# Zero-padded partial-row products and fewer TensorE waits in a fused conditioning and mixture-of-experts kernel

### What is the reference?

```python
def _fused_linear(x, W, qa, qb, scale, w):
    out = x @ W.T
    a = jnp.einsum('th,krh->tkr', x, qa)
    b = jnp.einsum('tkr,khr->tkh', a, qb)
    mix = jnp.einsum('tkh,tk->th', b, w)
    return out + scale[None, :] * mix
def expert(...):
    xe = x + w @ muW.T
    gate = silu(_fused_linear(xe, gW, gqa, gqb, gs, w))
    up = _fused_linear(xe, uW, uqa, uqb, us, w)
    return _fused_linear(gate * up, dW, dqa, dqb, ds, w)
```

### What does the change do?

Four edits go together. First, the product of 24 active rows at partitions 96 to 119 now takes rows 0 to 119 (`AROWS`): the rows of `A3` ahead of the 24 are set to zero once, so whatever finite data `Xg` holds there adds nothing. Second, the product of 64 rows (`Xu`, partitions 64 to 127) takes all 128 rows; for this the up tail's share of w @ muW.T moves from the `Xg` rows to the `Xu` rows, by other column ranges in `g_gate_up`. Third, since `adapters_in` now reads the `Xg` rows at partition 64, their load leaves `load_unit` and becomes `load_gate_rows`, behind a wait for `adapters_in` of the same unit; at the start it stands behind the store of chunk 6. Fourth, TensorE drops thirteen waits of a step which others imply. GpSimd sets three more pieces to zero, and the waits on zeros_ok go from 4 to 6, with a new one on TensorE.

```diff
+        AROWS = slice(0, APK.stop)
...
                 sp.dma_start(f32(Xu[n.p][0:3 * K, :]), packed).then_inc(pk_in[n.p], 16)
-                sp.dma_start(f32(Xg[n.p][KR:KR + 3 * K, :]), packed).then_inc(pk_in[n.p], 16)
...
+            def load_gate_rows(n):
+                part = packed_d[bass.ds(n.c * 3 * E + real(n.e) * K, K), :]
+                packed = bass.AP(part.tensor, part.offset, [[E * CH, 3], [CH, K], [1, CH]])
+                sp.wait_ge(a_mm[n.p], n.now)
+                sp.dma_start(f32(Xg[n.p][KR:KR + 3 * K, :]), packed).then_inc(pk_in[n.p], 16)
...
                     load_unit(cur)
                     load_unit(nxt)
                     store(NCH - 2)
+                    load_gate_rows(cur)
+                    load_gate_rows(nxt)
                     store(NCH - 1)
...
                     load_unit(nxt)
+                    load_gate_rows(nxt)
...
-                product(pa, [(A3[APK, n.w, :], Xg[n.p][APK, :])], first=False).then_inc(a_mm[n.p], 1)
+                product(pa, [(A3[AROWS, n.w, :], Xg[n.p][AROWS, :])], first=False).then_inc(a_mm[n.p], 1)
...
-                pe.wait_ge(hiA[n.p], n.now)
                 pe.wait_ge(loA[n.p], n.now)
-                pe.wait_ge(thiC[n.p], n.now)
                 pe.wait_ge(tloC[n.p], n.now)
-                pe.wait_ge(ad_sum[1 - n.p], n.last)
...
-                pe.wait_ge(mulC[1 - n.p], n.last)
                 product(pC[0:CW, :], from_h(n, XC, CW), last=False)
-                pe.wait_ge(vg_hi[n.p], n.now)
-                pe.wait_ge(vg_lo[n.p], n.now)
-                pe.wait_ge(xg_hi[n.p], n.now)
-                pe.wait_ge(vu_hi[n.p], n.now)
+                pe.wait_ge(xu_hi[n.p], n.now)
                 pe.wait_ge(vu_lo[n.p], n.now)
-                pe.wait_ge(xu_hi[n.p], n.now)
                 pe.wait_ge(pk_in[n.p], n.same * 32 + 32)
-                up = slice(KR, P)
...
-                    (w(n, 0, QUC, CW), Vu[n.p]), (w(n, 1, QUC, CW, up), Xu[n.p][up, :])],
+                    (w(n, 0, QUC, CW), Vu[n.p]), (w(n, 1, QUC, CW), Xu[n.p])],
...
-                pe.wait_ge(silA[1 - n.p], n.last)
...
-                pe.wait_ge(mulA[1 - n.p], n.last)
...
-                pe.wait_ge(hiC[n.p], n.now)
-                pe.wait_ge(loC[n.p], n.now)
-                pe.wait_ge(ad_hi[n.p], n.now)
                 pe.wait_ge(ad_lo[n.p], n.now)
...
                     pe.wait_ge(s_mul, 3 * NCH)
+                    pe.wait_ge(zeros_ok, 4)
                     adapters_in(cur, True)
...
-                g_rows(high, e, Wt[wp][:, 1, QGA:QGA + P + CW], slice(XGA, XGA + P + CW), g3g_ok, bank)
-                g_rows(low, e, Wt[wp][:, 1, QUB:QUB + P], slice(XUB, XUB + P), g3u_ok, bank)
+                g_rows(high, e, Wt[wp][:, 1, QGA:QGC + KR], slice(XGA, XC + KR), g3g_ok, bank)
+                g_rows(low, e, Wt[wp][:, 1, QUC + KR:QUB + P], slice(XC + KR, XUB + P), g3u_ok, bank)
...
+            pool.memset(f32(A3[0:APK.start, :, :]), 0.0)
...
                         pool.memset(f32(Xu[p][0:KR, :]), 0.0).then_inc(zeros_ok, 1)
+                    for p in (0, 1):
+                        pool.memset(f32(Xg[p][0:APK.start, :]), 0.0).then_inc(zeros_ok, 1)
```

More of the change, by code:

```diff
@@ L733, in _ @@
                     load_silu()
-                    act.wait_ge(zeros_ok, 4)
+                    act.wait_ge(zeros_ok, 6)
                     tail_silu(cur)
@@ L999, in _ @@
                 if prev is None:
-                    dve.wait_ge(zeros_ok, 4)
+                    dve.wait_ge(zeros_ok, 6)
                 with when(dve, t, (16,), more):
@@ L1125, in _ @@
             pool.memset(sC, 0.0).then_inc(zeros_ok, 1)
-            pool.wait_ge(zeros_ok, 4)
+            pool.wait_ge(zeros_ok, 6)
             for prev, cur, nxt, (t, j), more in steps(pool):
```

### What did one profiled run look like?

The page is one execution under the profiler, slowest core; times in us unless marked ns, Lnnn a source line. Parts: engine busy times, 40 slices in busy tenths (PEclk is TensorE's granted clock), DMA queues, the critical chain, the costliest instruction groups (busy, mean ns, idle before and its releaser), DMA issues.

```text
span 974.5 us, 15054 instructions
## 1 busy us (share of the span) xinstructions
PE 929.7 (95%) x3748; PEld 676.5 (69%) x3748; DVE 738.6 (76%) x1018; ACT 591.8 (61%) x940; POOL 392.2 (40%) x323
## 2 busy tenths in 40 slices
PE   4898999899999999999999999999999999999996
PEld 3676666577777777777777777777777777777774
DVE  6799897577777777777777777777777777777775
ACT  3666666566656665666666665666666666666663
POOL 4666764433333333333333333333333333332221
PEclk9999999999999999999999999999999999999999
DMA  6200112422232224222322232223222322212223
GB/s 218 92 22 22 39 28 69 134 77 67 70 129 64 67 67 130 67 66 67 130 67 66 66 121 69 66 72 118 68 69 73 118 67 67 75 58 67 74 84 142
DMA packets 39791, 78.77 MB, mean 81 GB/s; under 512 B 4640, under 2 KB 6048, under 8 KB 39776
## 3 DMA queue, kind: packets, MB, share of 16 engines
q1 hardware_dynamic: 39200, 78.43, 27.1%
q10 hardware_dynamic: 576, 0.17, 0.1%
HBM read 70.06 MB, written 8.52 MB: 81 GB/s over the span
## 4 chain that ended last, share of the span: by engine, by line
PE 71%; DVE 9%; issue 7%; ACT 6%; POOL 4%; DMA 1%; DVEq 0%; SPq 0%; POOLq 0%; ACTq 0%
PE ps L356 71%; ACT arena_r L580 3%; POOL arena_r L1092 1%; DVE arena_r L958 1%; POOL arena_r L1097 1%; ACT arena_f L580 1%; ACT L642 1%; ACT arena_f L615 1%; DVE arena_f L831 1%; POOL arena_f L1042 1%; DVE arena_f L780 1%; DVE arena_r L1018 1%; DVE arena_f L1007 1%; DVE arena_f L1016 1%; DVE arena_f L985 1%
## 5 line engine op out<-in xcount | busy, mean ns | idle before, releaser
L580 ACT ACTIVATE arena_r<-arena_f 64x512 fp32r<-64x512 f32 (+4 forms) x490 | 310.3, 636 | 188.4 <-DVE arena_f L1007 97.2
L356 PE MATMUL ps<-h_split,arena_r 128*128 (+3 forms) x1056 | 277.4, 402 | 2.7 <-DVE h_split L824 2.4
L1131 POOL TENSOR_TENSOR arena_f<-arena_f 128x512 f32<-128x512 f32 x64 | 83.2, 1300 | 439.7 <-ACT arena_f L725 439.7
L356 PE MATMUL ps<-arena_r 128*128 128x512 f32 (+3 forms) x880 | 236.3, 403 | 9.8 <-DVE arena_r L807 5.0
L356 PEld LDWEIGHTS ps<-h_split,arena_r 128*128 128x128 f32 (+1 forms) x1056 | 192.2, 186 | 60.0 <-issue 13.7
L356 PEld LDWEIGHTS ps<-arena_r 128*128 128x128 f32 (+3 forms) x880 | 163.2, 188 | 63.8 <-issue 20.4
L356 PE MATMUL ps<-h_split,W_even 128*128 (+3 forms) x768 | 206.3, 404 | 0.3 <-DVE a_packed L875 0.3
L356 PE MATMUL ps<-arena_r,W_even 128*128 128x512 f32 (+5 forms) x640 | 172.0, 401 | 0.0
L356 PEld LDWEIGHTS ps<-h_split,W_even 128*128 128x128 f32 (+1 forms) x768 | 139.9, 186 | 44.6 <-issue 11.2
L356 PEld LDWEIGHTS ps<-arena_r,W_even 128*128 128x128 f32 (+5 forms) x640 | 118.9, 186 | 41.6 <-issue 12.6
L580 ACT ACTIVATE arena_f<-ps 64x512 f32<-64x512 f32 (+2 forms) x96 | 55.3, 576 | 126.3 <-PE ps L356 112.9
(11 more groups left out here) (97 smaller groups left out, 856.3 us busy)
## 6 DMA issues: line engine op xcount, KB each, us to landing
arena_f<-soft_scratch SPq DMA_DIRECT2D x128, 256.0 KB, 3.5
arena_r<-packed_scratch SPq DMA_DIRECT2D x192, 48.0 KB
arena_f<-soft_scratch SPq DMA_DIRECT2D x64, 128.0 KB
raw<-in_raw SPq DMA_DIRECT2D x8, 996.0 KB, 5.0
y<-in_xT SPq DMA_DIRECT2D x8, 512.0 KB, 4.0
out_T<-y SPq DMA_DIRECT2D x8, 512.0 KB, 3.5
packed_scratch<-arena_r SPq DMA_DIRECT2D x24, 128.0 KB
scales<-in_scale SPq DMA_DIRECT2D x8, 368.0 KB, 3.7
```

What stands on the lines that cost most here:

```text
L356: mm = pe.matmul(out, lhsT, rhs, start=first and n == 0, stop=last and n == len(parts) - 1)
L580: return act.activation(out, in_, ACT.Copy)
L1131: pool.tensor_tensor(sC, sC, scl[cur.p], ALU.mult).then_inc(scC[cur.p], 1)
```

### How fast was the old version?

| what | us |
|---|---|
| three runs | 975.23, 978.48, 979.11 |
| median | 978.48 |
| span of the profiled execution, first to last instruction | 974.5 |
| TensorE products busy in it | 929.7 |
| VectorE busy | 738.6 |
| ScalarE busy | 591.8 |
| GpSimd busy | 392.2 |

### What happened to the run time?

Faster: a run takes 3.0% less time than it did.

The changed kernel takes 947.5 us (945.14, 946.37, 948.63 and 953.11); the kernel before, run with it, 978.8 us. The ratio is 0.9704, with a 95% interval of 0.967 to 0.9738. A second measurement beside other kernels gave 948.1 us and 0.9711 (0.9678 to 0.9743). The profiled execution took 945.14 us, its span is 943.3 us, against a span of 974.5 before.

The account below looks back on a forecast made before the run. TensorE was taken to set the end of steady units, with VectorE close behind. Padding -32.3 and the start +1.3 gave -31.0 us, from 978.5 to 947.5 us; forecast's own range 938 to 956, overall 929 to 962.

Parts of the forecast that it names:

- The crux: Steady units: VectorE has little more slack than TensorE gains, so it becomes the bound by 0.13 us, losing part of the gain.
- packed loop: Loop of VectorE and ScalarE without idle time, read after a change of expert: 11.30 us, against 11.96 for a unit.
- The sum of 32.3 us: Padded products' gain, capped by VectorE's waits for TensorE: all 30.6 us of L985's and 1.7 of L952's; ends 22 and 50.6.
- the mean wait of 0.54: L985's mean wait on VectorE, in us, set beside the 0.66 us that a fully packed unit can gain.
- Dropped waits: nothing: TensorE's dropped waits gain nothing, bounded at 0.01 us a unit, under 1 us in all; a loss is excluded.
- Gate rows, nothing is paid in the steady units: Gate-row load moved to the end of `load_unit`: six us remain before its first reader, so it costs nothing.
- The start: First unit's gate rows behind the chunk 6 store: TensorE waits up to 3.0 us; net +1.3, ends -0.8 and +4.
- Zeros and g_rows: GpSimd's extra clearing fits in idle time and g_rows keeps the same column sum: both free.
- The full gain: Rival: VectorE doesn't bind and all 50.6 us come through, 929 us; 8%.
- The slower case: Rival: GpSimd's L1135 starts before VectorE's L960 and stretches it by 1.09 us, giving 1003 us; 4%.

Follow-up runs that it names:

- the rows alone: The changed kernel with the thirteen waits put back on TensorE; padded rows and later gate rows stay: 954.87 us, ratio 0.9788 to the kernel before.
- the added work: One more VectorE instruction a unit, ahead of the one raising loA: 979.7 us added to the kernel before, 965.08 us added to the changed kernel.
- the waits-only kernel: The kernel before with the thirteen waits dropped and nothing else: 975.56 us, ratio 0.9988.
- Gate rows last: The changed kernel with gate rows issued behind the next expert's weight and scale loads, at the end of SyncE's step: 941.85 us, ratio 0.9643 to the kernel before.
- loA last: The changed kernel with down_adapter's two waits exchanged, tloC first: 950.27 us; with all thirteen waits back and down_adapter's others ahead of loA: 950.56 us.

### Why was the prediction right, and where it was not?

The time, 947.5 us forecast and measured, is right; of its steps two are wrong and two have the right size for partly other reasons. That the median is met to 0.1 us is luck: the four runs spread over 8 us, and two misses cancel, the dropped waits, which I put at nothing, and the changes of expert, where less came through than I counted. With the rows alone the time is 954.87, 7 us above the forecast.

*The crux* was right: padding frees 0.79 us on TensorE, and VectorE, whose packed loop I read as 11.30 us, becomes the bound. Steady units take 11.24 to 11.34 us, 11.28 in the mean, where I had 11.17 for TensorE alone. The sizes are too close to tell the two engines apart; the added work does, as in the steady units it is paid almost in full after and not at all before.

*The sum of 32.3 us* was measured as 32.7, 1.1 of it in the first unit with its other clock, but is made up otherwise. I took all of L985's wait, 30.6, and a quarter of L952's. L985's fell by 24.6 and L952's stayed at 6.8. What closed beside them is idle time ahead of L952 that the profile put to "issue" or did not list (12.6 us in all before, 8.6 after), and 2.0 us of VectorE's own time in two instructions (L1010 48.2 before and 44.4 after, L1018 44.9 and 46.7). So its waits for TensorE were not the bound on the gain for which I took them. A steady unit gained 0.66, the value of the packed loop, and not the mean wait of 0.54. At the changes of expert 0.20 a unit came through, where I had counted those units with the others.

*Dropped waits: nothing* failed, and with it the sentence that their worth is under 1 us in all. The argument, that a wait which is met costs nothing, held for a TensorE that never stops, and the waits-only kernel bears that out. But I had just forecast that TensorE would stop at loA, and didn't ask what then stands behind it: two more waits, (56.87 - 56.39) / 5 = 0.1 us in each steady unit, 5.6 us over all units in the two profiles.

*Gate rows, nothing is paid in the steady units* was right there and wrong at the change of expert. I named what is queued behind them as the next unit's first loads, wanted some 8 us on, and left out that the next expert's weights and scales stand in the same queue. There the `APK` rows are used 6.3 us after their issue, and TensorE waits for them. Gate rows last gives 5.7 us back, 3.3 to 5.2 of it at the changes of expert by the traces.

*The start*: the wait is 3.16 us where I had said up to 3.0. That +1.5 net came out, where I had taken +1.3, is luck, as 0.8 of it lies ahead of the moved loads. The gain of 0.8 from earlier `APK` rows was 0.1 (TensorE released at 180.88 instead of 181.00). The cause was half wrong too: not the place behind the store, but the loads ahead, set the landing.

*Zeros and g_rows* were free as forecast: GpSimd has cleared both pieces of `Xg` by 173.28, and TensorE's first products of the units, at 174.12, are released by VectorE as before.

*The rivals.* The full gain did not come, by the added work on VectorE. The slower case did not happen: L963, the former L960, still takes 0.69 us. The rule in the Trainium skill, "TensorE: Matmul & The Clock Gate", Part 3, "The mechanism", that a load overlaps running products only where the row groups differ, is contradicted by the padded load: all row groups in common with its neighbours, and 2.4 us of idle time in 64 loads apart from a DMA's 10.2, where the 24-row load had 22.1 apart from a DMA's 4.7. Another sentence of the Trainium skill fits what was seen: "TensorEngine Tiling (Array Packing)", "Key Properties", has a switch of tiling mode drain TensorE. The 0.39 to 0.40 us around each of the two odd products, in and out, agree with it, but no trace here names a mode, so the drain is not shown.

What makes a product odd stays open. Loads of 88 rows, over three of the four groups, are hidden in the kernel before:

```profile
L356 PEld LDWEIGHTS ps<-arena_r,W_even 88*128 88x128 f32 x32 | 6.0, 187 | 1.4
```

The two exposed ones have 24 and 64 rows and begin at partitions 96 and 64; the hidden ones have 88 rows and more and begin at 0. Padding changed both, so no run here tells the number of rows from the place where they begin.

### What carries over to other kernels?

A product over few rows in a stream of full ones can cost the products beside it too: read the starts, and if the rows can be filled with zeros, fill them. Before counting such a gain, look for the engine with the next longest loop and for the units in which the gap was covered already. And when an engine starts to wait where it never did, look again at all that stands behind that wait, on the engine and in its queues.

### What was not expected of the hardware?

A met wait on TensorE is free while the engine runs (thirteen of them: ratio 0.9988) and costs when it stands behind the one that stops: the load starts 0.053 us after loA with one wait behind it and 0.149 with three. With loA last it is 0.115, where the engine stops at tloC 0.07 us earlier. And a DMA of 48 KB issued 2.9 us earlier came only 0.4 us earlier behind several loads of 128 and 256 KB: 6.4 us from issue to the product that needs it, against 3.9 when it was issued later; issued ahead of most of these loads it was used 5.55 us later, without a wait.
